# DLRM tower on eight cores: the first chunk is built on chip, the half-filled tile is stacked, start-up loads go two at a time

### What does this kernel compute?

```python
e = jnp.stack([tbl_f[ids[:, f]] for f in range(39)], axis=1)       # b, 39, 16
x0 = xk = e
for idx, (W, b) in enumerate([(w0, b0), (w1, b1), (w2, b2)]):      # W: 39 x (39 or 64) x 128
    z = jnp.einsum('bhd,bkd,hks->bsd', x0, xk, W) + b[None, :, None]
    z = jax.nn.relu(z)
    if idx != 2:
        xk = z[:, :64, :]
        direct.append(z[:, 64:, :])
    else:
        direct.append(z)
z = jnp.sum(jnp.concatenate(direct, axis=1), axis=-1)              # b, 256
h = jnp.concatenate([z, dense_ctx], axis=1)
h = jnp.maximum(h @ W_top1 + b_top1, 0.0)
h = jnp.maximum(h @ W_top2 + b_top2, 0.0)
y = h @ W_top3
```

### What does the change do?

- Chunk 0 no longer goes through DRAM. Each looked-up block is spread over columns by a multiplication with a mask (`placed`), five matmuls with a selection matrix collect it in `z1`, twice on 103 partitions, and ScalarE and VectorE turn that into a rounded part and a rest (`x0_two`). Matmuls with pick matrices made from it then write the layer-0 pairs into PSUM (`first_pairs`) and the `xh` tiles of chunk 0, ten fills of two tiles that ScalarE copies out.
- Tile 19 is stacked: both halves hold field 38 and the same weights; in the lower half `high` is zero, so that `low` holds the product itself. Its two matmuls with w_high and w_low on `low` stand for three. Split tiles are now the last ones of a group.
- The weights are loaded by SyncE in eight pieces, two at a time, before the DRAM store of chunk 1; the gathers of chunks 1 and 2 are issued with two under way, and then one behind each of the first 16 lows.
- ScalarE reads layer 1 of chunk 0 out (`activate1(0)`) ahead of the highs of chunk 1, and the weights of layer 2 are split after layer 1 of chunk 0. Layer 0 of chunk 2 moves between the halves of layer 2 of chunk 0.
- The MLP's weights and activations use space of `xh` and `pair0` once these are free.

```diff
...
 WHOLES = TK - SPLITS
-SPLIT_TILES = [(layer, part * GT + at) for layer in (1, 2) for part in range(PARTS) for at in range(SPLIT[part])]
-WHOLE_TILES = [(layer, part * GT + at) for layer in (1, 2) for part in range(PARTS) for at in range(SPLIT[part], GT)]
+SPLIT_TILES = [(layer, (part + 1) * GT - SPLIT[part] + at) for layer in (1, 2) for part in range(PARTS) for at in range(SPLIT[part])]
+WHOLE_TILES = [(layer, part * GT + at) for layer in (1, 2) for part in range(PARTS) for at in range(GT - SPLIT[part])]
...
-GATHER_FIRST = 4
-WARM = 16
+GATHER_FIRST = 15
+UNDER_WAY = [LOOKUPS, 2, 2]
+GATHER_EACH = 16
+WARM = 24
+BRIDGE = 20
...
-        if c + 1 < CHUNKS:
-            order += [Group(0, c + 1, part) for part in range(len(PARTS0))]
-        if c:
-            order += [Group(2, c - 1, part) for part in range(PARTS)]
+        after = [Group(0, c + 1, part) for part in range(len(PARTS0))] if c + 1 < CHUNKS else []
+        if c == 1:
+            order += [Group(2, 0, part) for part in range(2)] + after + [Group(2, 0, part) for part in range(2, PARTS)]
+        else:
+            order += after + [Group(2, c - 1, part) for part in range(PARTS if c else 0)]
...
+def is_stacked(part):
+    return part == PARTS - 1
...
+        own_row = sel_sb[:, SEL_W + PICK_W:]
         bias_sb = small_sb[:, 0:3]
         bt1_sb = small_sb[:, 3:3 + M1]
...
         PIECES = 2
         stage = [xh[:, 2 * PARTS + i].rearrange("p t w -> p (t w)")[:, 0:SPLITS * S]
                  .rearrange("p (t s) -> p t s", s=S) for i in range(PIECES)]
+        placed = xh[:, PARTS]
+        picks = low[0:PAIRED].rearrange("p s t w -> p (s t w)")
...
         def xh_slot(c, part):
             return (c * PARTS + part) % SLOTS
-        def xh_loads(c):
-            return 2 * 16 * (c // AHEAD + 1)
+        def halves(part):
+            many = GT - is_stacked(part)
+            pieces = [(0, 0, 2 * part * GT, GT), (HALF, 0, (2 * part + 1) * GT, many)]
+            return pieces + [(HALF, many, 2 * part * GT + many, 1)] * (many < GT)
+        def xh_loads(c, part):
+            return 16 * len(halves(part)) * (c // AHEAD + (c % AHEAD > 0))
+        def loads_of(c):
...
             for i, some in enumerate((slice(0, LOOKUPS), slice(LOOKUPS, N_LOOKUPS))):
                 sp.dma_start(ids_sb[:, :, some], ids[:, :, some]).then_inc(s_ids[i], 16)
+            sp.dma_start(w0_sb[0:ROWS0], w0_fwd).then_inc(s_w0, 16)
+            sp.dma_start(w0_swapped[0:ROWS0], w0_swp).then_inc(s_w0, 16)
+            def load_stage(i, part):
+                first, last = i * SPLITS, (i + 1) * SPLITS - 1
+                if part == 0:
+                    sp.dma_start(stage[i][:, 0:GT], w12[:, first:first + GT, :]).then_inc(s_stage[i][0], 16)
+                    return
+                sp.dma_start(stage[i][:, GT:SPLITS - 1], w12[:, first + GT:last, :]).then_inc(s_stage[i][1], 16)
+                for lo in (0, HALF):
+                    sp.dma_start(stage[i][lo:lo + HALF, SPLITS - 1:SPLITS], w12[0:HALF, last:last + 1, :]
+                                 ).then_inc(s_stage[i][1], 16)
+            def load_whole(i, part):
+                at = slice(i * WHOLES + part * GT, i * WHOLES + (part + 1) * GT)
+                sp.dma_start(w_whole[:, at, :], w12[:, 2 * SPLITS + at.start:2 * SPLITS + at.stop, :]
+                             ).then_inc(s_whole[i][part], 16)
+            sp.wait_ge(s_first[0], 16)
+            load_stage(0, 0)
+            sp.wait_ge(s_w0, 32)
+            load_stage(0, 1)
+            sp.wait_ge(s_stage[0][0], 16)
+            load_whole(0, 0)
+            sp.wait_ge(s_stage[0][1], 3 * 16)
+            load_whole(0, 1)
+            sp.wait_ge(s_whole[0][0], 16)
+            load_stage(1, 0)
+            sp.wait_ge(s_whole[0][1], 16)
+            load_stage(1, 1)
+            sp.wait_ge(s_stage[1][0], 16)
+            load_whole(1, 0)
+            sp.wait_ge(s_stage[1][1], 3 * 16)
+            load_whole(1, 1)
             def store_x0(c):
...
                                  ).then_inc(s_xh[slot], 16)
-            store_x0(0)
-            for c in range(AHEAD):
+            store_x0(1)
+            for c in range(1, AHEAD):
                 load_pair0(c)
-                store_x0(c + 1)
+                sp.wait_ge(s_x0col, 1)
                 if c == AHEAD - 1:
                     sp.wait_ge(s_wlow, PIECES)
                 for part in range(PARTS):
+                    if part == PARTS // 2:
+                        store_x0(c + 1)
                     load_xh(c, part)
-            sp.dma_start(wt1_sb[:], wt1[0:2 * P, :].rearrange("(k p) m -> p k m", p=P)).then_inc(s_top, 16)
-            sp.dma_start(wt1d_sb[:], wt1[2 * P:2 * P + D, :]).then_inc(s_top, 16)
-            sp.dma_start(wt2_sb[:], wt2.rearrange("(k p) m -> p k m", p=P)).then_inc(s_top, 16)
             for c in range(3, CHUNKS):
                 load_pair0(c)
                 if c + 1 < CHUNKS:
...
             def look_up(at):
                 pool.indirect_dma_start(emb[:, at, :], None, table,
                                         bass.IndirectOffsetOnAxis(ap=rows_sb[:, at:at + 1], axis=0)
-                                        ).then_inc(s_gather[at // LOOKUPS], 16)
+                                        ).then_inc(s_gather[at // LOOKUPS] if at >= GATHER_FIRST else s_first[at], 16)
+            pool.memset(ident[:], 0.0).then_inc(s_ident, 1)
+            pool.wait_ge(s_ident, 1)
+            pool.affine_select(ident[:], ident[:], [[-1, P]], ALU.not_equal, 1.0, base=0, channel_multiplier=1
+                               ).then_inc(s_ident, 1)
             for i, some in enumerate((slice(0, LOOKUPS), slice(LOOKUPS, N_LOOKUPS))):
                 pool.wait_ge(s_ids[i], 16)
                 pool.tensor_tensor(rows_sb[:, some], ids_sb[:, 0, some], ids_sb[:, 1, some], ALU.add).then_inc(s_rows, 1)
                 pool.wait_ge(s_rows, i + 1)
-                for n in range(some.start, min(some.stop, GATHER_FIRST * LOOKUPS)):
+                for n in range(some.start, min(some.stop, GATHER_FIRST)):
+                    if n >= LOOKUPS:
+                        pool.wait_ge(s_first[n - UNDER_WAY[n // LOOKUPS]], 16)
                     look_up(n)
-            at = GATHER_FIRST * LOOKUPS
+            at = GATHER_FIRST
             for s in range(len(SUBS)):
                 pool.wait_ge(s_high, s + 1)
+                if s == 0:
+                    pool.wait_ge(s_fillps, FILLS)
+                    pool.wait_ge(s_hzero, 1)
                 if s >= LOWS:
                     pool.wait_ge(s_lowsum, s - LOWS + 1)
                 pool.tensor_tensor(low_sub(s), prod_sub(s), high_sub(s).bitcast(F32), ALU.subtract).then_inc(s_low, 1)
-                if at < N_LOOKUPS and s % (2 * PARTS) < LOOKUPS:
+                if at < N_LOOKUPS and (s < GATHER_EACH or s % (2 * PARTS) < LOOKUPS):
                     look_up(at)
                     at += 1
...
-            act.dma_start(w0_swapped[0:ROWS0], w0_swp).then_inc(s_w0, 16)
-            act.wait_ge(s_x0[0], 16 * 3)
-            for i in range(PIECES):
-                act.dma_start(stage[i], w12[:, piece(i), :]).then_inc(s_stage[i], 16)
+            act.wait_ge(s_ids[0], 16)
             act.dma_start(small_sb[:], small).then_inc(s_small, 16)
             act.dma_start(dense_t[:], dense_t_in).then_inc(s_small, 16)
-            act.dma_start(w_whole[:], w12[:, 2 * SPLITS:2 * TK, :]).then_inc(s_whole, 16)
-            for i in range(PIECES):
-                act.wait_ge(s_stage[i], 16)
+            act.wait_ge(s_sel, SEL_PARTS)
+            def pick_from(first, pattern):
+                return bass.AP(sel_sb, SEL_W + first, [[SEL_W + PICK_W + RW, PAIRED]] + pattern)
+            act.activation(pick_pair[:, 0:ROWS0].rearrange("p (j f) -> p j f", f=FIELDS),
+                           pick_from(0, [[0, JT], [1, FIELDS]]), ACT.Copy).then_inc(s_pick, 1)
+            act.activation(pick_pair[:, ROWS0:].rearrange("p (t j f) -> p t j f", j=JT, f=FIELDS),
+                           pick_from(0, [[1, T0], [T0, JT], [1, FIELDS]]), ACT.Copy).then_inc(s_pick, 1)
+            for part in range(PARTS):
+                act.activation(pick_xh[:, part * GT * P:(part + 1) * GT * P]
+                               .rearrange("p (t h k) -> p t h k", h=2, k=HALF),
+                               pick_from(2 * part * GT, [[1, GT], [GT, 2], [0, HALF]]), ACT.Copy).then_inc(s_pickxh, 1)
+            act.wait_ge(s_pickxh, PARTS)
+            act.activation(pick_xh[:, (TK - 1) * P:].rearrange("p (h k) -> p h k", k=HALF),
+                           pick_from(2 * (PARTS - 1) * GT + GT - 1, [[0, 2], [0, HALF]]), ACT.Copy).then_inc(s_pickxh, 1)
+            def fill(i):
+                act.wait_ge(s_fillps, i + 1)
+                act.activation(xh[:, 0:PARTS].rearrange("p s t w -> p (s t w)")[:, 2 * i * W:2 * (i + 1) * W],
+                               fill_ps[FILL_BANK[i]], ACT.Copy).then_inc(s_fill, 1)
+            def split_weights(i):
```

(190 more changed lines are left out.)

62 lines of the change are left out of this document (36 added, 26 removed).

### What did one profiled run look like?

How to read it: one execution, slowest core, us unless ns; L and a number is a source line. 1 busy time by engine, 2 the same in 40 slices (tenths; PEclk the granted TensorE clock), 3 DMA queues, 4 the chain that set the end, 5 groups by cost and what they waited for, 6 DMA issues and landing times.

```text
span 368.9 us, 5454 instructions; the slowest of 8 cores (364.8 to 368.9 us)
## 1 busy us (share of the span) xinstructions
PE 323.0 (88%) x1884; PEld 293.7 (80%) x1884; DVE 231.5 (63%) x198; ACT 154.8 (42%) x266; POOL 276.5 (75%) x214
## 2 busy tenths in 40 slices
PE   0006478599999999999999999999999999999997
PEld 0005357499999999999999999999999999999985
DVE  1002263676777868686868686868686886868510
ACT  0021051427272727272727272727272636354313
POOL 2776046756989898989898989898989693939630
PEclk9999579699999999999999999999999999999999
DMA  3169999999999998989799989998989899800000
GB/s 100 13 172 238 231 210 229 234 230 227 229 216 232 209 215 165 226 166 225 144 225 197 220 154 226 189 234 166 223 171 227 169 223 205 189 1 2 1 2 0
DMA packets 36962, 63.99 MB, mean 173 GB/s; under 512 B 22299, under 2 KB 25980, under 8 KB 36806
## 3 DMA queue, kind: packets, MB, share of 16 engines
q1 hardware_dynamic: 33506, 59.49, 73.4%
q10 hardware_dynamic: 868, 3.48, 3.5%
q0 software_dynamic: 2560, 0.66, 3.0%
HBM read 62.58 MB, written 1.03 MB: 172 GB/s over the span
## 4 chain that ended last, share of the span: by engine, by line
PE 81%; DMA 11%; POOL 3%; issue 3%; SPq 1%; ACT 0%; DVE 0%; DVEq 0%
PE z L523 18%; PE z L513 11%; PE z L530 10%; PE z_odd L523 9%; PE z_even L523 9%; PE z_even L530 5%; PE z_odd L530 5%; PE z L542 5%; DMA xh<-x_rows 4%; DMA x_rows<-emb 3%; PE z_even L542 3%; PE z_odd L542 2%; POOL emb L329 2%; DMA emb<-in_table_dram,rows_sb 2%; DMA ids_sb<-in_ids_dram 2%
## 5 line engine op out<-in xcount | busy, mean ns | idle before, releaser
L346 POOL TENSOR_TENSOR low<-prod,high 128x768 fp32r<-128x768 f32 (+1 forms) x128 | 197.0, 1559 | 55.7 <-ACT high L415 54.8
L415 ACT ACTIVATE high<-prod 128x768 fp32r<-128x768 f32 (+1 forms) x128 | 91.2, 734 | 90.8 <-DVE prod L474 90.3
L474 DVE TENSOR_TENSOR prod<-xh,xk 128x1280 f32<-128x1280 f32 x64 | 92.0, 1482 | 35.4 <-ACT xk L368 30.2
L523 PE MATMUL z<-prod,w_whole 128*128 128x256 f32 x320 | 82.6, 390 | 8.4 <-ACT direct L368 5.8
L329 POOL DMA_INDIRECT emb<-in_table_dram,rows_sb x80 | 77.8, 972 | 15.4 <-issue 12.3
L523 PEld LDWEIGHTS z<-prod,w_whole 128*128 128x128 f32 x320 | 57.8, 196 | 14.6 <-ACT direct L368 6.0
L513 PE MATMUL z<-prod,w_sb 117*128 117x256 f32 (+1 forms) x224 | 55.8, 391 | 8.2 <-DVE prod L474 8.2
L474 DVE TENSOR_TENSOR prod<-xh,xk_odd 128x1280 f32<-128x1280 f32 x32 | 46.3, 1484 | 14.7 <-POOL low L346 7.4
L530 PE MATMUL z<-high,w_high 128*128 128x256 f32 x160 | 54.1, 363 | 0.0
L474 DVE TENSOR_TENSOR prod<-xh,xk_even 128x1280 f32<-128x1280 f32 x32 | 46.5, 1485 | 10.6 <-POOL low L346 7.4
L513 PEld LDWEIGHTS z<-prod,w_sb 117*128 117x128 f32 (+1 forms) x224 | 41.9, 197 | 13.6 <-issue 8.6
(11 more groups left out here) (63 smaller groups left out, 332.9 us busy)
## 6 DMA issues: line engine op xcount, KB each, us to landing
xh<-x_rows SPq DMA_DIRECT2D x128, 320.0 KB, 10.0
pair<-x_rows SPq DMA_DIRECT2D x48, 273.0 KB
x_three<-x_rows SPq DMA_DIRECT2D x48, 39.0 KB
emb<-in_table_dram,rows_sb POOLq DMA_INDIRECT x80, 7.8
xh<-in_w_dram ACTq DMA_DIRECT2D x2, 640.0 KB, 8.3
w_whole<-in_w_dram ACTq DMA_DIRECT2D x1, 1280.0 KB, 17.9
wt_sb<-in_W_top_dram SPq DMA_DIRECT2D x2, 512.0 KB, 14.2
x_rows<-emb SPq DMA_DIRECT2D x16, 32.0 KB, 2.9
```

The lines of the kernel that those rows point to most:

```text
L346: pool.tensor_tensor(low_sub(s), prod_sub(s), high_sub(s).bitcast(F32), ALU.subtract).then_inc(s_low, 1)
L415: act.activation(high_sub(s), prod_sub(s), ACT.Copy).then_inc(s_high, 1)
L474: dve.tensor_tensor(prod_tiles(n), one, other.unsqueeze(1).broadcast_to([rows, many, W]), ALU.mult).then_inc(s_prod, 1)
L523: pe.matmul(acc, w_whole[:, whole_at(g.layer, g.part) + at, :], prod_tiles(n)[:, SPLIT[g.part] + at, :], start=first, stop=False)
```

### What were the times without the change?

| | |
|---|---|
| time, median of 3 | 371.67 us (370.18 to 372.47) |
| profiled execution: time; span of the slowest core | 370.71 us; 368.9 us |
| spans of the eight cores | 364.8 to 368.9 us |
| busy: PE, DVE, ACT, POOL | 323.0, 231.5, 154.8, 276.5 us |
| chain that ended last: PE, DMA, POOL | 81%, 11%, 3% |
| DMA, all queues | 63.99 MB, mean 173 GB/s |
| for one chunk: 8 `xh` loads, 3 `pair0`, 3 `x0_three`, 3 stores | 320.0, 273.0, 39.0 KB each; 32.0 + 24.0 + 7.0 KB |
| weights of layers 1 and 2 | 2 x 640.0 KB and 1280.0 KB |
| one gather on GpSimd | 972 ns, x80 |
| mean of a low on GpSimd, of a product on DVE, of a high on ACT | 1559, 1482, 734 ns |

### What happened to the run time?

New time over old: 0.9435, so faster.

The changed kernel takes 350.50 us (median of 4 runs, lowest 348.78) beside 370.93 us for the kernel before on the same chip: a ratio of 0.9435, 95% interval 0.9365 to 0.9504, or 20.4 us less. A second measurement, beside three of the experiments and on their chip, gave 348.55 us, ratio 0.9388 (0.9321 to 0.9455). The profiled execution has a span of 347.0 us on its slowest core, beside 368.9 us. In one of the four runs (370.64 us), and in one of the four with part of the DMA traffic put back further down (379.67 us), cores of one die ran at a lower granted clock, and the ratios rest on the other runs.

What follows compares the result with a forecast made beforehand. The prediction took data, not arithmetic, to bound the kernel at the start. From 371.7 us it took 26 for the earlier full stretch and 3.8 for the stacked tile, added 1 for gathers: 343 us, range 335 to 352.

Steps and rivals of the forecast that it cites:

- That data and not arithmetic bound the start: At the start, chunk data through DRAM in one queue bound the kernel; chunk 1's layer 1 starts only at 68.89 us.
- Layer 0 of chunk 0 done at 26 us, layer 1 from 30 to 40 us: Chunk 0 on chip: lookups summed by 19 us, pair products at 23, layer 0 done at 26, layer 1 about 30 to 40.
- Full work from near 43 us on, 26 us sooner: Chunk 1's xh lands between 38 and 46 us, so TensorE's full stretch begins near 43 instead of 68.89 us: 26 us gained.
- TensorE never idle from there on: After the start, TensorE is never idle and the last 300 us are pure matrix work, read from the kernel before.
- The stacked tile worth 3.8 us: One matmul less per chunk and layer, 0.12 us each, 32 times: 3.8 us, all on the path.
- 1 us for the gathers that GpSimd issues between its lows: GpSimd issues a gather behind each of the first 16 lows; 1 us allowed as a cost.
- The way to a slower kernel, a DMA stream at 172 GB/s: If the started-earlier DMA stream ran at 172 GB/s, a chunk would take 21.2 us, the end near 376 us; slower: 0.02.

### Why the prediction held in its range, and where it was off

The main cause of the measured gain: chunk 0's 3.6 MB no longer stand in the DMA queues ahead of chunk 1's data, and chunk 0 itself is done before that data comes, so layer 1 of chunk 1 starts at 47.71 instead of 68.89 us. With 2.1 MB of that traffic put back as loads that nobody uses, and chunk 0 still built on chip and summed just as early, the kernel took 360.93 instead of 348.55 us. In proportion to the bytes the whole 3.6 MB would be about 21 us, an estimate from these two times.

Both halves were needed, as the rows of the kernel before show (core 6, slowest):

```profile
40.53 0.31 DVE L449 MEMSET w_whole<- 64x128 f32 x2 [6.86 <-DMA w_whole<-in_w_dram]
40.87 2.09 DVE L474 TENSOR_TENSOR prod<-pair,x_ps 117x1024 f32<-117x1024 f32 x2
...
56.61 2.08 DVE L474 TENSOR_TENSOR prod<-pair,x_ps 117x1024 f32<-117x1024 f32 x2 [2.09 <-DMA pair<-x_rows]
59.32 1.89 PE L513 MATMUL z<-prod,w_sb 117*128 117x256 f32 x8
...
62.91 0.89 ACT L368 ACTIVATE xk<-z,small_sb 64x256 f32<-64x256 f32 x2 [7.72 <-PE z L513]
```

What came last there was the weights: VectorE had to clear the unused half of tile 19 in `w_whole` before its first product, and that load landed only at 40.5 us. Layers 0 and 1 of chunk 0 then ran one after the other, and on all eight cores TensorE went from them into layer 0 of chunk 1 without a pause (at 59.32 us on this core), as chunk 1's pairs had come just before, at 56.61 us. In the changed kernel the weights of layer 1 have landed by 18.91 us and chunk 0 is summed by 35.8 us. With chunk 0 early and chunk 1's pairs still at 56.61 us, layer 0 of chunk 1 could have started some 1.3 us sooner (a product takes 1.4 us to reach TensorE, 38.19 to 39.56 us in the changed kernel), and with the pairs early and chunk 0 as before, not at all; these are estimates. The run with the loads put back shows the first of the two: TensorE finished chunk 0 and then waited 16.0 us for chunk 1. How much of the gain the earlier weights would give without the rest was not run.

The account of the spans, 368.9 to 347.0 us, is 21.9 us: 21.2 us at the start of layer 1 of chunk 1; about 2.6 us given back by the next three chunks (layer 0 of chunk 4 starts 116.18 - 96.93 = 19.3 us sooner, though three shorter steps had added 0.7 us); and some 12 steps of 0.23 us, 2.8 us. Against the forecast that is 4.8 us less at the start and 2.6 us given back, which make the difference between 343 and 350.5 us. The measured time lies inside the forecast range of 335 to 352 us by 1.5 us. The range was wide enough for two steps that failed; it did not hold because each of them came out.

Point by point:

- That data and not arithmetic bound the start: right, but with the wrong data named. The forecast had layer 1 of chunk 1 start at 68.89 us in the kernel before because chunk 1's `xh` load ended the chain of waits. That load landed at 59.74 us, 9 us earlier; the product waited for ScalarE's `xk` of 62.91 us, and so for chunk 0's layers, which had waited for the weights until 40.5 us (rows above).
- Layer 0 of chunk 0 done at 26 us, layer 1 from 30 to 40 us: measured 21.3 and 28.65 to 35.8 us. The chain on chip was shorter than guessed, and on the slowest core that was worth nothing, as chunk 1's pairs came later.
- Full work from near 43 us on, 26 us sooner: this step failed. Layer 1 of chunk 1 began at 47.71 us on the slowest core, 21.2 us sooner; over the cores it was 42.7 to 47.7 us, and 43.8 to 50.5 us in a second measurement, so the guess fits the fastest cores only. The sum was bytes over 228 GB/s, but the DMA moved only 121 GB/s from 25 to 35 us: chunk 1's rows are gathered, stored and loaded in three trips that wait for one another. The store went out at 23.52 us, the pair loads from 28.68 us on, and the pairs reached VectorE at 38.19 us. Where TensorE had idled for 3.7 us it then ran at a granted clock of 0.83, the mean of 35 to 45 us, with matmuls at 1.2 GHz in it, and took 3.04 us for eight instructions that take 1.89.
- TensorE never idle from there on: also failed. I carried over from the kernel before that everything behind the start is full. Started 21 us sooner, TensorE used up the lead of the loads, and lost 3.0 us in 65 to 85 us for chunk 3's data: 1.56 us for a high that ScalarE did only after a copy of chunk 3's `x0_three`, for whose load it waited 3.93 us, and 1.41 us for chunk 3's pairs. Moving chunk 3's store behind chunk 2's `xh` loads did not help (350.85 us): gather, store and pair load then took 8.70, 9.19 and 7.56 us one after the other, the pairs came no earlier, and ScalarE's copy held the high back for 3.02 us. Twelve more matmuls to bridge TensorE's idle time ahead of layer 0 of chunk 1 kept that layer at full speed (1.89 us on every core) and brought nothing either (349.65 us), as these waits took the earlier start in.
- The stacked tile worth 3.8 us: right. Its steps are 0.23 us shorter, 3.7 us over 16 chunks, and undoing it alone cost 4.4 us.
- 1 us for the gathers that GpSimd issues between its lows: TensorE waited no time for a low on the slowest core and 2.1 us on core 0; the gathers' price is more their late landing, in the 3 us above.
- The way to a slower kernel, a DMA stream at 172 GB/s: it didn't come. The stretch from 104 to 123 us moved 251 GB/s.

The Trainium skill, "DMA: Bandwidth & Descriptors", section "Issuing engines are not separate DMA queues", says that transfers started by SyncE, ScalarE and GpSimd run on the same 16 DMA engines and interleave. The traces agree: a gather issued by GpSimd landed in about 4 us beside the paced weights (3.80 and 4.38 us) and, in the run with chunk 3's store moved, in 8.70 us beside SyncE's `xh` loads.

What stays open is what pacing prevents. With all start-up transfers issued at once the five runs took 354.69 to 357.81 us, with die 1 the longer one each time. On the four cores of that die increments of TensorE's semaphores came late, on one core by 7 us, and ScalarE waited up to 9.9 us; the cores of die 0 lost nothing. Why they came late no run shows. The Trainium skill, "Runtime: NRT & Kernel Launch", section "Instruction fetch mechanics", says that each sequencer fetches its next page of instructions through a DMA queue of its own, and a fetch held up by the burst of weights would be a candidate. The trace speaks against it: on the core that stood still longest neither instruction queue has a packet between 8 and 28 us, and the matmul had been started. Nor was it tried to gather chunk 3 earlier, or to let ScalarE copy chunk 3's `x0_three` later.

### What carries over to other kernels?

At start-up, ask which data is last to arrive for the first work that never stops again, and count its trips one after another, each with the landing time that a full queue gives, beside the bytes over bandwidth. Work taken off a shared queue is worth what waits behind it. Where two things end within 3 us of each other, as chunk 0 and chunk 1's pairs did here, moving one of them alone is worth next to nothing, and the chain of waits shows only one of the two. A wait that stands early in an engine's order, like ScalarE's for chunk 3's load, also holds back all that comes behind it. When a start moves up by a chunk, look again at the stages behind it: slack that was there for the old start is used up, and what was hidden there becomes a wait.

### What was not expected of the hardware?

- Putting 2.1 MB of loads that nobody uses ahead of chunk 1's cost about 12 us, more than the 9.4 us that they take at 228 GB/s: 4.3 us passed until SyncE issued chunk 1's pair loads, and these took 7.1 us longer to arrive. TensorE idled 16.0 us, and its granted clock was 0.50 in 45 to 55 us.
- A store of 63 KB landed within 4.5 us of its first issue where the loads before it had gone out 10 us earlier, and after 10.4 us behind nine queued `xh` loads.
- With 2.6 MB of weights issued at once, increments of TensorE's semaphores were recorded up to 7 us late on four cores, all on one die. ScalarE and VectorE stood still there for up to 9.9 and 3.7 us; the other die's cores did not.
